# Where ten of 160 count scatters stand in a two-layer graph network

**Profile.** How to read it: one execution, slowest core, us unless ns; L and a number is a source line. 1 busy time by engine, 2 the same in 40 slices (tenths; PEclk the granted TensorE clock), 3 DMA queues, 4 the chain that set the end, 5 groups by cost and what they waited for, 6 DMA issues and landing times. The chain is left out here.

```text
span 2580.1 us, 32093 instructions
## 1 busy us (share of the span) xinstructions
PE 2206.3 (86%) x12459; PEld 1934.3 (75%) x12459; DVE 1109.8 (43%) x1567; ACT 582.5 (23%) x930; POOL 1159.0 (45%) x670
## 2 busy tenths in 40 slices
PE   4998889859389687999999999995898982999997
PEld 4998878659388466999866666662798982889896
DVE  7577758636244685222155555554303104111111
ACT  4221213310020323000133333332101021222221
POOL 3087868533422435445378888884133100111111
PEclk9999989979699797999999999996999965999999
DMA  6654566588573112331367776775513159478962
GB/s 214 263 116 103 104 165 162 47 171 133 122 139 57 33 18 101 103 74 33 98 223 237 230 238 222 241 236 178 211 42 106 43 170 378 162 261 268 320 195 51
DMA packets 253526, 404.15 MB, mean 157 GB/s; under 512 B 145863, under 2 KB 170206, under 8 KB 247010
## 3 DMA queue, kind: packets, MB, share of 16 engines
q1 hardware_dynamic: 80556, 275.82, 31.4%
q0 software_dynamic: 148512, 58.56, 15.3%
q10 hardware_dynamic: 24342, 68.19, 7.9%
HBM read 250.16 MB, written 151.64 MB: 156 GB/s over the span
## 5 line engine op out<-in xcount | busy, mean ns | idle before, releaser
L76 PE MATMUL ps<-rh,wh 128*128 128x418 f32 x1344 | 505.4, 376 | 115.4 <-DVE rl L1474 76.9
L219 POOL DMA_INDIRECT cnt_flat<-edge_counts x160 | 326.7, 2042 | 371.5 <-DMA cnt_flat<-edge_counts 313.0
L77 PE MATMUL ps<-rl,wh 128*128 128x418 f32 x1344 | 482.7, 359 | 0.0
L78 PE MATMUL ps<-rh,wl 128*128 128x418 f32 x1344 | 481.5, 358 | 0.0
L76 PE MATMUL ps<-wh,rh 128*128 128x256 f32 x1280 | 372.7, 291 | 43.4 <-DVE xres L803 20.6
L211 POOL DMA_INDIRECT w_flat<-edge_weights x160 | 331.2, 2070 | 143.3 <-DMA w_flat<-edge_weights 51.4
L76 PEld LDWEIGHTS ps<-rh,wh 128*128 128x128 f32 x1344 | 259.6, 193 | 170.6 <-issue 121.3
L77 PE MATMUL ps<-wl,rh 128*128 128x256 f32 x1280 | 370.5, 289 | 0.0
L78 PE MATMUL ps<-wh,rl 128*128 128x256 f32 x1280 | 367.8, 287 | 0.0
L76 PEld LDWEIGHTS ps<-wh,rh 128*128 128x128 f32 x1280 | 249.4, 195 | 46.2 <-DVE xres L803 22.0
L77 PEld LDWEIGHTS ps<-rl,wh 128*128 128x128 f32 x1344 | 261.5, 195 | 7.4 <-issue 3.6
(11 more groups left out here) (343 smaller groups left out, 3395.2 us busy)
## 6 DMA issues: line engine op xcount, KB each, us to landing
raw<-moe SPq DMA_DIRECT2D x64, 512.0 KB, 5.2
moe_hi<-wh SPq DMA_DIRECT2D x64, 512.0 KB, 2.6
moe_lo<-wl SPq DMA_DIRECT2D x64, 512.0 KB, 4.1
expert_high<-moe_hi SPq DMA_DIRECT2D x16, 1376.0 KB, 14.3
expert_low<-moe_lo SPq DMA_DIRECT2D x16, 1376.0 KB, 18.3
w_flat<-small_rows POOLq DMA_DIRECT2D x4, 4096.0 KB, 26.3
raw<-w_flat POOLq DMA_DIRECT2D x24, 512.0 KB, 5.6
expert_high<-moe_hi SPq DMA_DIRECT2D x8, 1536.0 KB, 24.9
```

The source lines that it names most:

```text
L76: pe.matmul(out, lh, rh, start=first, stop=False)
L77: pe.matmul(out, lh, rl, start=False, stop=False)
L78: return pe.matmul(out, ll, rh, start=False, stop=last)
L219: pool.indirect_dma_start(out=cnt_flat[:, :], out_offset=bass.IndirectOffsetOnAxis(ap=self.c_index[:, t:t + 1], axis=0), in_=self.count[:, ...
```

**Timings so far.**

- median of 3 runs: 2589.12 us (2587.22 to 2598.75)
- profiled execution: 2581.95 us, span 2580.1 us
- TensorE matmul busy: 2206.3 us (86%)
- VectorE busy: 1109.8 us (43%)
- GpSimd busy: 1159.0 us (45%)
- count scatters, 160 issues: 326.7 us busy, 371.5 us idle before them, 313.0 of it until the count scatter before had landed
- last count scatter: starts at 1772.59 us, takes 2.01 us
- last store of the random features (`att_s`): issued at 1787.70 us
- first read of the counts (`gcn`): issued at 1792.05 us

**Computes.**

```
# x: 1250 x 1024; src, dst: 20000 edges; edge_weight: 20000
xn = layernorm(x)
W  = zeros(1024, 1024).at[src, dst].add(edge_weight)            # 160 weight scatters of 125 edges
x  = x + (xn @ W.T + bias) + (linear_attention(xn) @ Wo + bo)   # Wo is l0_o: the projection "out0"; W: "sparse"
x  = x + int8_product(layernorm(x), rhs)                        # "ffn8"
xn = layernorm(x)
h  = xn @ W1.T + b                                              # graph rows "vh"
deg = zeros(1250).at[src].add(1) + 1;  norm = deg[src]**-.5 * deg[dst]**-.5
g  = segment_sum(norm * h[dst], src)   # done as a dense count matrix C (160 count scatters) times h: "gcn"
x  = x + g + feature_attention(xn)                              # random features "fa"
x  = x + mixture_of_8_experts(layernorm(x))
```

**Patch.** Ten count scatters leave the projection: none follows the rounds of weight scatters there. Three go to the int8 stage (24 to 27), four to the graph rows (46 to 50), three to the random features, where the first three steps issue two instead of one (72 to 75). The sum stays 160, their order and form too.

```
-        COUNT_SHARES = {"out0": [2] * 5, "sparse": [0, 0, 0, 3, 0, 3, 0, 2], "ffn8": [24], "vh": [46], "fa": [1] * 72}
+        COUNT_SHARES = {"out0": [0] * 5, "sparse": [0, 0, 0, 3, 0, 3, 0, 2], "ffn8": [27], "vh": [50], "fa": [2] * 3 + [1] * 69}
```

**After the run.** New time over old: 1.0052, so slower.

The changed kernel takes 2602.06 us (median of 18 runs) against 2588.28 us for the kernel before (18 runs): ratio 1.0052, 95% interval 1.0035 to 1.0068, so it is slower by some 13.5 us. The profiled execution of it took 2600.09 us. The runs of the changed kernel also spread more, 2587.70 to 2618.99 us against 2581.40 to 2601.23.

What follows compares the result with a forecast made beforehand. The prediction held that GpSimd's count chain matters only where GpSimd ends a stage last; the projection's next load stays behind VectorE's rounding and later stages cost nothing. Sum: 0 to 5 us off 2589.12, so 2586 us, range 2576 to 2596.

Steps and rivals of the forecast that it cites:

- a time within 0.5% of before as the likeliest case: Whole kernel: time within 0.5% of before, chance 0.79; faster by over 0.5% had 0.14, slower by over 0.5% had 0.07.
- GpSimd isn't the last to finish in the projection, so at most 2 us are won there: Projection's end: the sparse weights' load stays behind VectorE's last rounding (674.45 us), so at most a microsecond or two is won.
- Less scatter traffic helps the first added transfers by 0 to 4 us: Projection: the first added transfers, whose landing takes 7.66 us up to 689.85, may gain 0 to 4 us.
- The weight scatters draw closer together and may cost the projection's own loads as much, 0 to 4 us: Projection: remaining weight scatters draw closer and may cost its own loads as much as the first added transfers gain.
- The int8 stage (27 counts) and the graph rows (50) end as before: Both stages: last counts end near 957.0 and 1241.0 us, before VectorE's 959.69 and the next stage's 1246.14; no cost.
- Three more counts in the random features, about 12 us on GpSimd, cost nothing: Random features: three early counts, about 12 us; last count ends at 1774.60, last store issued at 1787.70; no cost.
- The strongest way to a slower time: both filled stages overrun and the crowded scatters delay the loads by 10 us, 2604 us: Fitted stages overrun through slower-landing scatters, crowded weight scatters delay projection loads some 10 us: 2604 us; slower by over 0.5%: 0.07.

**Why the prediction was wrong.**

The forecast was 2586 us (2576 to 2596), with a time within 0.5% of before as the likeliest case; it came out at 2602.06 us against 2588.28, a ratio of 1.0052 (1.0035 to 1.0068).

**The main cause.** The ten counts had set the pace of the weight scatters beside them. All counts form one chain, so the second count after each four weights held GpSimd until the first had landed (22.4 us at the longest), by when the four had landed too (none of the next four had to wait for its chain), and only then did the next four go out. Without the counts a weight scatter goes out as soon as the one before it in its own chain (there are four) has landed, so that new ones go out while others are still in flight. When a burst of four 627 KB fetches for the next stage meets them, the stores of the int8 weights, which VectorE rounds beside the projection, land late: up to 24.2 us after issue, 12.7 before. There is one buffer for them, so VectorE waits 29.4 us before its roundings instead of 1.7. Its evictions (the adding of the eight results of TensorE to the activations) stand behind that wait in its order, and TensorE has a product in its own order that needs the last rounding: it waits there 16.6 us in four pieces instead of 5.2 in one. From the first to the eighth eviction it takes 115.1 us instead of 100.5, once at a granted clock of 0.58. What shows it: with only a wait put in that lets each round of four weight scatters land before the next, and no count put back, the ratio to the kernel before was 1.0004 (0.9992 to 1.0015), VectorE's wait 4.4 us and the eight evictions 99.7 us. With pairs instead of rounds the wait was 3.0 us and the evictions took 100.4 us. On the chip of the rounds of four, a kernel with the ten counts gone from the projection and no wait put in took 108.4 us for them. The burst's share rests on one trace: with the scatters unpaced and the fetches moved behind the stores, the eight evictions took 101.8 us, but the ratio stayed at 1.0072 (1.0041 to 1.0103).

**Point by point**

- *GpSimd isn't the last to finish in the projection, so at most 2 us are won there.* Right: GpSimd's last scatter was out 42 us before VectorE's last rounding, and the next load still followed that rounding.
- *Less scatter traffic helps the first added transfers by 0 to 4 us.* At the low end: GpSimd waited 7.41 us for them to land, 7.66 before.
- *The weight scatters draw closer together and may cost the projection's own loads as much, 0 to 4 us.* This is the step that failed. The direction was right, the size and the path were not: the projection took 15.5 us more, 14.6 of them between its first and last eviction. The first eviction, for which the projection's own loads are needed, came 2.0 us later after the first load (47.3 against 45.3 us). Only the wait of the loads was thought of; that a wait for a store sits in VectorE's in-order stream, in front of the evictions and of what TensorE needs, was not. Nor were the ten counts seen as what kept the rounds of weight scatters apart.
- *The int8 stage (27 counts) and the graph rows (50) end as before.* Right: GpSimd was done 2.07 and 2.91 us ahead of the others. With these filled but the projection as before, the ratio was 1.0018 (1.0006 to 1.0030), some 4 us that no stretch of that trace accounts for, so a small share of the loss may be theirs.
- *Three more counts in the random features, about 12 us on GpSimd, cost nothing.* The cost is right, 545.8 against 545.9 us, the working is not, and it held by little. The forecast left the last count where it was before, 13.1 us ahead of the stage's last store. It came 11.5 us later, measured from the stage's first load, and ended 1.6 us ahead of that store (1804.16 against 1805.76 us). A second count takes 7 us or so and not 4, and with ten of them the stage grew to 584.5 us.
- *The strongest way to a slower time: both filled stages overrun and the crowded scatters delay the loads by 10 us, 2604 us.* The time came near this, but neither stage overran, and the crowded scatters did their harm by a store and not by the loads. That the two times are close is chance.

The profiled pair shows 18 us more, of which 5.0 lie ahead of the projection. That part isn't the change's: six other kernels whose program is the same up to there reached that load between 516.4 and 526.3 us.

How the scatters slow the other transfers is not shown. From 620 to 635 us the DMA engines were 0.81 busy and moved 54 GB/s, against 0.82 and 177 GB/s before, yet the scatters took 1.5% of the engines' time there (25.8% before) and ScalarE's queue, with the burst, 79.8% (26.7%). By the Trainium skill, "DMA: Bandwidth & Descriptors", section "Queues, rings and completion order", each DMA engine goes round the queues that it has work for, a packet at a time. Such turns are not seen in this stretch: SyncE's queue, with a 256 KB store issued at 616.9 us that landed 24.2 us later, had 3 packets and ScalarE's had 171. Whether the engines had that store's packets before them no run here tells.

**What stays open.** The changed kernel was measured on one chip and the runs with a pace on two others, and each kernel has one trace. How many scatters in flight are too many wasn't tried. Nor is it settled how an early stream and a later burst add up: the unpaced stream started 21 us later had waits as long (33.6 us) and yet the ratio 0.9999 (0.9974 to 1.0025); the stage's first loads, free of scatters, had brought the first eviction 20 us forward. The kernel with the fetches moved took 1.0072 of the time before, some 19 us; its trace, of the fastest of five executions, shows only some 3 us, in the stretch after the projection.

**What to carry to other kernels.**

Work that is taken off an engine off the critical path may have been the pace of what that engine issues next: before moving it, ask what will be issued sooner and which short transfers it will meet. Look for waits on a store inside the in-order stream of a busy engine; a single output buffer turns a slow landing into a stall of everything behind it. And if an issue has to be held back, hold it with a plain wait whose end is known to lie ahead of the deadline: rounds of four cost nothing, rounds of two made the weights 8.65 us late.

**What the runs showed that was not expected.**

- Fewer scatters in a stage don't mean faster ones: with 30 in the projection the weights landed in a median of 17.8 and 20.1 us (two traces), with 20 in rounds of four in 22.4 us, with 20 without a pace in 20.4 to 26.1 us (four traces). Only pairs were quicker, 10.2 us.
- Keeping scatters away from a stage's first 22 us brought its first eviction from 47.3 (45.3 before the change) to 27.5 us after its first load. This is larger than anything that the change was forecast to win.
- With other transfers in flight the issue itself can take long: SyncE's queue needed 3.92 us for a 256 KB store that takes 0.33 us otherwise, and in the run with ten counts in the random features ScalarE's queue took 14.84 us for the four fetches (2.81 us in the changed kernel).
- A second count in one step of the random features waits 3.0 to 5.7 us for the first to land, and ten such steps cost the stage 38.6 us where three cost none.
